# Attention output projection placed inside the second feed-forward, one token tile ahead

## The edit

The two functions of the last two stages become one, `out_ffn`. It projects the four blocks of the first tile, normalises them, and then runs the four feed-forward tiles; during the slices 1 to 5 of a tile it puts in the transposes and the products of the next tile's four blocks, one per slice. The sum x2 stays in one of two buffers on chip, so its store and both reloads fall away. The hidden products now have two banks of PSUM instead of four; two are used for the transposes and the products of the projection. The loops over tiles are unrolled. In the first feed-forward, VectorE's wait for the row scales (`row_back`) moves from the end of the first tile's pass to the operation that reads them.

```diff
@@ ffn() is removed; in ffn_project(), vector engine
             def signs(z, u):
                 if u == V:
+                    dve.wait_ge(q.row_back, 16)
                     dve.wait_ge(mm_ready, UNITS * z + u + 1)
...
             main(0, None, True)
-            dve.wait_ge(q.row_back, 16)
             with dve.Fori(0, NT - 2) as z:
...
@@ output_projection() is removed and out_ffn() added
+def out_ffn(nc, sem, W, attn_out, src, dst, o_scratch):
...
+        pb = lambda n: c.enter_context(nc.psum_tensor(f"o_{n}", [P, TT], F32))
+        up_bank, y_bank, x_bank = [pb(f"up{w}") for w in range(2)], [pb(f"y{s}") for s in range(SUB)], [pb(f"x{i}") for i in range(2)]
+        xin, xres = W["xin"], [W["xres"], sb("xres1", [P, SUB, D], F32)]
...
+        TURN_O, STATS_AT, NORM_AT = 1, 7, 9
...
+            def load_rows(t):
+                if t > 0:
+                    sp.wait_ge(o_turned, SUB * t)
+                    sp.dma_start(ain[:, :, :], tile(attn_out, t)).then_inc(ain_ready, 16)
+                if t >= 2:
+                    sp.wait_ge(out_stored, 16 * (t - 1))
+                sp.dma_start(xres[t % 2][:, :, :], tile(src, t)).then_inc(res_ready, 16)
+
+            load_rows(0)
             sp.dma_start(o_sign.rearrange("p k d -> p (k d)").bitcast(F32), o_scratch).then_inc(o_ready, 16)
+            load_rows(1)
+            for t in range(NT - 1):
+                sp.wait_ge(y_done, SUB * (t + 1))
+                sp.dma_start(tile(dst, t), xres[t % 2][:, :, :]).then_inc(out_stored, 16)
+                if t + 2 < NT:
+                    load_rows(t + 2)
...
+            for t in range(NT):
                 for s in range(SUB):
+                    k = SUB * t + s
+                    pool.wait_ge(signs_ready, k + 1)
+                    nc.gpsimd.tensor_tensor(fin[k % 2][:, :], fin[k % 2][:, :], neg[k % 2][:, :], ALU.add).then_inc(pool_cleaned, 1)
+                    pool.wait_ge(cleaned, k + 1)
+                    pool.wait_ge(res_ready, 16 * (t + 1))
+                    nc.gpsimd.tensor_tensor(xres[t % 2][:, s, :], fin[k % 2][:, :], xres[t % 2][:, s, :], ALU.add).then_inc(added, 1)
+                chain.enter(t * RSTD_LINKS)
+                pool.wait_ge(stats_ready, t + 1)
+                pool.sem_inc(chain.apart, 1)
+                rstd_on_pool(nc, chain, mv, ve, rstd, tmp, W["neg_half"], rstd_ready, XGAIN)
...
+            def signs(k):
+                dve.wait_ge(mm_ready, k + 1)
+                if k >= 2:
+                    dve.wait_ge(cleaned, k - 1)
+                nc.vector.tensor_tensor(raw[k % 2][:, :], x_bank[1][:, :], W["vo_scale"][:, KVD:], ALU.mult).then_inc(scaled, 1)
+                dve.wait_ge(scaled, k + 1)
+                if k >= 2:
+                    dve.wait_ge(added, k - 1)
+                split_by_sign(nc, raw[k % 2][:, :], fin[k % 2][:, :], neg[k % 2][:, :], signs_ready)
+                mask_finite(nc, raw[k % 2][:, :], mask[k % 2][:, :], mask_ready)
+
+            def keep_finite(k):
+                dve.wait_ge(pool_cleaned, k + 1)
+                dve.wait_ge(mask_ready, k + 1)
                 dve.sem_inc(chain.apart, 1)
+                nc.vector.copy_predicated(fin[k % 2][:, :], mask[k % 2][:, :], raw[k % 2][:, :]).then_inc(cleaned, 1)
...
+            def stats_of(t):
+                dve.wait_ge(added, SUB * (t + 1))
+                chain.enter(t * SUB)
+                layernorm_stats(nc, dve, chain, xres[t % 2], stats, mv, stats_ready)
...
+            def normalise(t):
+                dve.wait_ge(rstd_ready, t + 1)
+                if t > 0:
+                    dve.wait_ge(turned, SUB * t)
                 for s in range(SUB):
+                    last = nc.vector.tensor_scalar(xin[:, s, :], xres[t % 2][:, s, :], mv[:, s, 0:1], rstd[:, s:s + 1],
+                                                   ALU.subtract, ALU.mult)
+                last.then_inc(xn_ready, 1)
...
+            def main(t):
+                for m in range(HC):
+                    s = m - TURN_O - 1
+                    k = SUB * (t + 1) + s
+                    if t + 1 < NT and 0 <= s < SUB:
+                        attn_low(k)
+                    if t + 1 < NT and 0 <= s - 1 < SUB:
+                        signs(k - 1)
+                    hidden(t, m)
+                    if t + 1 < NT and 0 <= s - 1 < SUB:
+                        keep_finite(k - 1)
+                    hidden_low(t, m)
+                    if t + 1 < NT and m == STATS_AT:
+                        stats_of(t + 1)
+                    if t + 1 < NT and m == NORM_AT:
+                        normalise(t + 1)
+                if t + 1 < NT:
+                    xT_low(t + 1)
+                dve.wait_ge(down_done, HC * (t + 1))
+                for s in range(SUB):
+                    nc.vector.scalar_tensor_tensor(xres[t % 2][:, s, :], y_bank[s][:, :], 0.5, xres[t % 2][:, s, :],
+                                                   ALU.mult, ALU.add).then_inc(y_done, 1)
...
+            attn_low(0)
+            for k in range(SUB):
+                if k + 1 < SUB:
+                    attn_low(k + 1)
+                signs(k)
+                if k > 0:
+                    keep_finite(k - 1)
+            keep_finite(SUB - 1)
+            stats_of(0)
+            normalise(0)
+            xT_low(0)
+            for t in range(NT):
+                main(t)
...
+            def main(t):
+                for m in range(HC):
+                    s = m - TURN_O - 1
+                    if t + 1 < NT and 0 <= s < SUB:
+                        attn_high(SUB * (t + 1) + s)
+                    silu(t, m)
+                    hidden_high(t, m)
+                if t + 1 < NT:
+                    xT_high(t + 1)
...
+            def attn_turn(k):
+                t, s = k // SUB, k % SUB
+                if t > 0:
+                    pe.wait_ge(ain_ready, 16 * t)
+                if k > 0:
+                    pe.wait_ge(o_lo_done, k)
+                rows_in = ain if t > 0 else xin
+                for i in range(DC):
+                    last = nc.tensor.transpose(x_bank[0][:, i * P:(i + 1) * P], rows_in[:, s, i * P:(i + 1) * P], W["ident"][:, :])
+                last.then_inc(o_turned, 1)
+
+            def attn_project(k):
+                pe.wait_ge(o_lo_done, k + 1)
+                if k % SUB > 0:
+                    pe.wait_ge(scaled, k)
+                for i in range(DC):
+                    for j, at in enumerate((aT_hi, aT_lo)):
+                        last = nc.tensor.matmul(x_bank[1][:, :], at[k % 2][:, i, :], o_sign[:, i, :],
+                                                start=(i == 0 and j == 0), stop=(i == DC - 1 and j == 1))
+                last.then_inc(mm_ready, 1)
+
+            def turn(t, s):
+                if s == 0:
+                    pe.wait_ge(xn_ready, t + 1)
+                    pe.wait_ge(o_lo_done, SUB * (t + 1))
+                if s == 1:
+                    pe.wait_ge(scaled, SUB * (t + 1))
+                if s >= 2:
+                    pe.wait_ge(xT_lo_done, SUB * t + s - 1)
                 for k in range(DC):
+                    last = nc.tensor.transpose(x_bank[s % 2][:, k * P:(k + 1) * P], xin[:, s, k * P:(k + 1) * P], W["ident"][:, :])
                 last.then_inc(turned, 1)
 
+            def up(t, m):
+                n, c0 = rows(m), t * HC + m
+                cols = slice(m * P, m * P + n)
+                for w in range(2):
+                    if c0 > 0:
+                        pe.wait_ge((a_read, b_read)[w], c0)
...
+                    last.then_inc((a_ready, b_ready)[w], 1)
+
+            def down(t, m):
+                n, c0 = rows(m), t * HC + m
+                if m == 0 and t > 0:
+                    pe.wait_ge(y_done, SUB * t)
+                pe.wait_ge(h_lo_done, c0 + 1)
...
+            def main(t):
+                pe.wait_ge(xT_lo_done, SUB * (t + 1))
+                up(t, 0)
+                for m in range(1, HC - 1):
+                    up(t, m)
+                    down(t, m - 1)
+                    if t + 1 < NT:
+                        s = m - TURN_O - 1
+                        if 0 <= s < SUB:
+                            attn_project(SUB * (t + 1) + s)
+                        if 0 <= s + 1 < SUB:
+                            attn_turn(SUB * (t + 1) + s + 1)
+                up(t, HC - 1)
+                if t + 1 < NT:
+                    turn(t + 1, 0)
+                    turn(t + 1, 1)
+                down(t, HC - 2)
+                if t + 1 < NT:
+                    turn(t + 1, 2)
+                    turn(t + 1, 3)
+                down(t, HC - 1)
+
+            pe.wait_ge(W["first_rows"], 16)
+            attn_turn(0)
             pe.wait_ge(o_ready, 16)
+            for k in range(SUB):
+                if k + 1 < SUB:
+                    attn_turn(k + 1)
+                attn_project(k)
+            for s in range(SUB):
+                turn(0, s)
+            for t in range(NT):
+                main(t)
...
```

(243 more changed lines are left out.)

89 lines of the change are left out of this document (25 added, 64 removed).

## What the kernel has to compute

```python
def bitnet_linear(x, weight, scale_param):
    s = jnp.maximum(jnp.mean(jnp.abs(weight), axis=1), 1e-08)
    binary_w = jnp.sign(weight / s[:, None])
    y = jnp.einsum('bsi,oi->bso', x, binary_w) * (s * scale_param)[None, None, :]
    return jnp.nan_to_num(y, nan=0.0, posinf=1000000.0, neginf=-1000000.0)
...
a = jnp.einsum('bsd,hd->bsh', x, W1)
b = jnp.einsum('bsd,hd->bsh', x, W3)
h = jax.nn.silu(a) * b
ffn = jnp.einsum('bsh,dh->bsd', h, W2)
...
x = x + 0.5 * ffn(layernorm(x))
x = x + attn(layernorm(x))          # ends in bitnet_linear(out, o_weight, o_scale)
x = x + 0.5 * ffn(layernorm(x))
```

## Where the time went without the edit

| | us |
|---|---|
| median of three runs | 1733.05 |
| profiled execution | 1731.17 |
| its span in the trace | 1729.3 |
| TensorE busy, whole span | 1606.0 (93%) |
| VectorE busy | 1052.0 (61%) |
| ScalarE busy | 809.5 (47%) |
| GpSimd busy | 184.2 (11%) |
| from 1272.5 to 1364.5 us: TensorE, VectorE, GpSimd busy in 92.0 us | 50.36, 70.65, 50.39 |

### One profiled run, no edit

How to read it: one execution, slowest core, us unless ns; L and a number is a source line. 1 busy time by engine, 2 the same in 40 slices (tenths; PEclk the granted TensorE clock), 3 DMA queues, 4 the chain that set the end, 5 groups by cost and what they waited for, 6 DMA issues and landing times. The chain is left out here.

```text
span 1729.3 us, 24540 instructions
## 1 busy us (share of the span) xinstructions
PE 1606.0 (93%) x8186; PEld 745.6 (43%) x8268; DVE 1052.0 (61%) x1434; ACT 809.5 (47%) x1443; POOL 184.2 (11%) x198
## 2 busy tenths in 40 slices
PE   2998999999879999999999999999976599999998
PEld 1665565565413333333333333333234356555555
DVE  6564445443578888888888888888639422223212
ACT  2552222323137777777777777777741112121111
POOL 3122211202100002210000000000017200000000
PEclk9999999999869999999999999999989699999999
DMA  4221112122101101111111011110126201010000
GB/s 127 63 71 57 44 41 81 49 67 71 46 1 27 33 17 51 52 33 45 34 28 30 22 29 32 32 32 24 32 80 199 92 1 63 10 35 38 24 25 25
DMA packets 84391, 80.51 MB, mean 47 GB/s; under 512 B 31648, under 2 KB 62560, under 8 KB 83936
## 3 DMA queue, kind: packets, MB, share of 16 engines
q1 hardware_dynamic: 84320, 79.57, 15.1%
HBM read 51.35 MB, written 27.79 MB: 46 GB/s over the span
## 5 line engine op out<-in xcount | busy, mean ns | idle before, releaser
L1419 DVE TENSOR_REDUCE at_negmax<-at_max 128x1 f32<-128x1024 f32 x512 | 608.9, 1215 | 123.9 <-PE at_max L1627 118.8
L1553 ACT ACTIVATE at_prob<-at_s 128x512 f32<-128x512 f32 x990 | 538.4, 597 | 196.9 <-PE at_s L1658 179.4
L1658 PE MATMUL at_s<-deq 128*128 128x512 bf16 x910 | 289.6, 385 | 9.7 <-ACT at_prob L1553 4.3
L1627 PE MATMUL at_max<-deq 96*128 96x512 bf16 x1024 | 277.8, 391 | 16.7 <-DVE at_negmax L1419 10.9
L1668 PE MATMUL at_o<-at_prob,vst 128*32 128x512 f32 x2048 | 273.6, 606 | 6.6 <-issue 2.4
L1658 PEld LDWEIGHTS at_s<-deq 128*128 128x128 bf16 x990 | 81.8, 97 | 307.6 <-ACT at_prob L1553 275.2
L509 DVE SCALAR_TENSOR_TENSOR ffn_h<-ffn_up,up_scale,ffn_sil 128x512 f32<-128x512 f32 (+1 forms) x44 | 33.0, 751 | 227.4 <-ACT ffn_sil L546 227.4
L1627 PEld LDWEIGHTS at_max<-deq 96*128 96x128 bf16 x1024 | 97.4, 98 | 149.3 <-DVE at_negmax L1419 50.9
L1126 PE MATMUL f_up<-f_xT_hi,up_hi 128*128 128x512 f16 (+1 forms) x352 | 134.1, 381 | 4.7 <-DVE f_h L913 4.7
L578 PE MATMUL ffn_up<-ffn_xT_hi,up_hi 128*128 128x512 f16 (+1 forms) x352 | 134.8, 383 | 1.4 <-DVE ffn_xT_lo L499 1.4
L546 ACT ACTIVATE ffn_sil<-ffn_up,up_scale 128x512 f32<-128x512 f32 (+1 forms) x44 | 30.3, 688 | 225.9 <-PE ffn_up L578 225.9
(11 more groups left out here) (208 smaller groups left out, 1800.8 us busy)
## 6 DMA issues: line engine op xcount, KB each, us to landing
deq<-qparts SPq DMA_DIRECT2D x192, 64.0 KB, 2.2
qparts<-f_parts SPq DMA_DIRECT2D x12, 384.0 KB, 2.6
xin<-in_x SPq DMA_DIRECT2D x4, 1024.0 KB, 7.2
xres<-in_x SPq DMA_DIRECT2D x4, 1024.0 KB, 5.3
x<-xres SPq DMA_DIRECT2D x4, 1024.0 KB, 4.7
attn_out<-at_out SPq DMA_DIRECT2D x16, 256.0 KB, 2.6
op_res<-x SPq DMA_DIRECT2D x16, 256.0 KB, 2.8
x<-op_res SPq DMA_DIRECT2D x16, 256.0 KB, 2.0
```

Of the source, the lines that this page charges most:

```text
L1419: nc.vector.tensor_reduce(negmax[half][:, col:col + 1], max_bank[j % 2][:, :], AX.X, ALU.max, negate=True).then_inc(max_read, 1)
L1553: nc.scalar.activation(prob[n % 2][:, h, :], bank_of(s, wide), ACT.Exp).then_inc(exp_done, 1)
L1627: last = nc.tensor.matmul(max_bank[j % 2][:, half * TT:(half + 1) * TT], qst[i][0:SROWS, t // SUB, h, t % SUB * P:(t % SUB + 1) * P], kst[ ...
L1658: nc.tensor.matmul(bank_of(s, wide), kst[i][:, kt * P:(kt + 1) * P], qst[i][:, half, h, :], start=True, stop=True).then_inc(s_ready, 1)
```

## Timing with the edit

Run time went down by 1.6%.

| | before | after |
|---|---|---|
| median, us | 1731.82 (1730.52 to 1733.72) | 1703.70 (1702.42 to 1704.51) |
| ratio after to before, 95% interval | | 0.9839 (0.9823 to 0.9855) |
| profiled execution, its span, us | 1731.17, 1729.3 | 1704.49, 1702.6 |

The change makes the kernel 28 us faster.

What follows compares the result with a forecast made beforehand. VectorE was taken to pace the projection and TensorE alone to bound the feed-forward: 1733 us - 43 saved + 30 added to TensorE - 4.7 for the moved wait = about 1715 us, range 1704 to 1728 us.

Steps and rivals of the forecast that it cites:

- About 43 us saved ahead of the feed-forward: Projection stage: twelve of 16 blocks leave the path, 48.4 us less about 5 us given back, saving about 43 us.
- 48.4 us for twelve blocks: Projection stage: twelve blocks at VectorE's pace of 4.03 us each leave the path, 48.4 us.
- 5 us given back: Ahead of the feed-forward: sign weights queue behind a 1 MB load, GpSimd works in turn, statistics start late; about 5 us lost.
- About 30 us added to TensorE: Feed-forward: twelve blocks become work for TensorE, which has no idle time, adding about 30 us in all.
- 12 blocks of 2.6 us: Feed-forward: each block's eight products and four short transposes, at 0.217 us each, cost TensorE at most 2.6 us.
- About 4.7 us from the moved wait: First feed-forward: the wait idled TensorE for 4.67 us; its new place is long behind the load's landing, saving about 4.7 us.
- VectorE would not be felt inside the tiles: Feed-forward tiles: VectorE's 4.03 us per block fit beside a slice of some 8 us, so little waiting for it.
- the rival of the prediction with some 1763 us: Feed-forward slices: TensorE waits out VectorE's block work in all twelve, adding 48 us, about 1763 us; slower had chance 0.07.
- The saved store and the two reloads of the residual sum: Projection to feed-forward: removed store, reloads and stage boundary were taken as within the estimate of about 43 us saved.

## Review

### Why the prediction was right in kind and just outside its range

The main cause of the measured outcome: twelve of the sixteen row blocks of the output projection no longer run in a stage of their own at VectorE's pace, but beside the feed-forward, where each costs only TensorE's time for it. The stretch ahead of the feed-forward fell from 91.41 to 45.19 us, and the feed-forward grew from 364.70 to 390.44 us: 20.5 us net. The other 6 us are a wait of VectorE in the first feed-forward, moved to where its data is read. With all sixteen blocks projected ahead, but the rest of the change kept, the two stretches together took 456.1 us, as before the change (453.1 us in another profile of the same two stages), and the kernel took 0.9968 of the time before, against 0.9839.

The mechanism was forecast as it happened: VectorE paces the projection, TensorE paces the feed-forward, and a block moved there costs TensorE's time. The forecast of 1715 us, from 1733 - 43 + 30 - 4.7, failed by the sizes of its three terms, which all erred to the same side. The step that failed most is the price of the work added to TensorE.

- "About 43 us saved ahead of the feed-forward": measured 46.2 us. It was put together from 48.4 us for twelve blocks less 5 us given back. Both parts were too small, and so they partly cancelled. The 4.03 us for a block were read from two neighbouring blocks. From the first to the last scaled block it was 64.1 us before (fifteen gaps of 4.27 us on average, the statistics of the first tile among them) and is 10.0 us (three gaps of 3.35 us), so 54.0 us went. Given back were 3.4 us ahead of the first scaled block, where TensorE now waits 7.33 us for the sign weights instead of 2.9 us, and 4.4 us behind the last one, where cleaning, addition, statistics and normalisation follow one another.
- "About 30 us added to TensorE": measured 25.7 us, the largest miss. It was priced at 12 blocks of 2.6 us. The price of a product held (eight in 1.8 us), but the four transposes of a block were taken as four matmuls of 0.217 us and take 0.44 us together. A block costs 2.24 us where a slice is compared with one without; the three tiles with blocks are 9.0 us longer each, 27.0 us in all, and the ends of the stretch give 1.3 us back, in part because the granted clock at its start was 0.50 for 4.4 us before and for about 3 us after.
- "About 4.7 us from the moved wait": measured 6.2 us in the trace of the changed kernel; the move alone took 6.9 us off the time (interval 4.2 to 9.5). The step counted only TensorE's idle time and put the clock behind it at nothing. The granted clock fell to 0.50 behind that gap (0.66 on average over 5 us), the matmuls there came 0.43 us apart instead of 0.216 us, and so the gap cost 6.5 us in the trace. With the wait moved, and the gap gone, the clock was 1.00 there.

The three misses, 3.2 + 4.3 + 1.5 us, are 9 us together. The range allowed 11 us below the forecast, but two small parts came on top. The forecast started from a time before of 1733 us, and the runs beside the changed kernel gave 1731.82 us. And the medians lie 28.1 us apart, the two profiled executions, from which the terms are measured, 26.7 us.

That VectorE would not be felt inside the tiles was right: ten more operations on VectorE for each block raised its busy time in a tile from 37.74 to 55.11 us and left the tile at 98.6 us. So the rival of the prediction with some 1763 us, in which TensorE waits out VectorE's work in each of the twelve slices, did not occur. Leaving out half the products of these blocks took 11.0 us from the stretch, 0.91 us for four matmuls; what a block costs there is TensorE's time and nothing else that was found.

The saved store and the two reloads of the residual sum were counted within the 43 us. No gain of theirs is seen: with them saved, but the blocks projected ahead, the stretch up to the feed-forward was 94.1 us, not shorter than the 91.4 us before. Before the change no idle time of VectorE in the two stretches ended with a load or a store, so they ran beside other work, all but the last store. GpSimd's last addition ended at 1356.79 us and the transposes of the feed-forward began at 1359.55 us, and in these 2.76 us no engine computed (busy time by stretch: the length, then the busy time and count of TensorE, its weight loads, VectorE, ScalarE and GpSimd, the granted clock, the DMA share and GB/s):

```profile
1356.79:1359.55 2.76, 0.00 (x1) 0.03 (x1) 0.00 (x0) 0.00 (x0) 0.00 (x1) 0.50 0.24 95
```

That pause went with the stage boundary, but the statistics of the first tile, which had begun ahead of the last block, now follow it, and the end of the stretch grew by the 4.4 us named above.

### What to carry to other kernels

Work of a stage that one engine paces can be put beside a stage that another engine fills; it then costs what the full engine takes for it (here 2.24 us a block instead of some 4), and the stage shrinks to the part that must come first. Price the added work by its kind: a short transpose is not a long matmul. A wait at the end of a loop pass that belongs to an operation far behind costs its idle time (here 4.67 us) and, where TensorE falls idle with it, the slow matmuls after it (here about 1.5 us).

### What the runs showed of the hardware

The copy under a mask on VectorE took 1.55 to 1.60 us in fourteen of the sixteen blocks of the projection stage before the change (0.73 and 0.74 us in the last two) and 0.71 to 0.77 us after it, for the same shape. The timelines show why; first VectorE and GpSimd before:

```profile
1342.12 1.55 DVE L1899 COPY_PREDICATED op_fin<-op_neg,op_raw 128x512 f32<-128x512 int32 x1 [0.16 <-DVE op_neg L637]
...
1341.71 1.38 POOL L1858 TENSOR_TENSOR op_fin<-op_fin,op_neg 128x512 f32<-128x512 f32 x1 [0.94 <-DVE op_neg L632]
```

Then after, where the copy falls between GpSimd's operations and another operation of VectorE meets one:

```profile
1288.80 0.71 DVE L1652 COPY_PREDICATED o_fin<-o_mask,o_raw 128x512 f32<-128x512 int32 x1
1286.77 1.43 DVE L418 TENSOR_SCALAR o_fin<-o_raw 128x512 f32<-128x512 f32 x1 [0.28 <-POOL xres L1622]
...
1286.63 1.29 POOL L1619 TENSOR_TENSOR o_fin<-o_fin,o_neg 128x512 f32<-128x512 f32 x1
```

The copy that began at 1342.12 us ended 0.58 us behind GpSimd's addition, and the clipping at 1286.77 us, 0.43 us long elsewhere, ended 0.28 us behind one: these operations of VectorE end shortly behind GpSimd's, as if they had waited for it. The Trainium skill has a rule for this in "SBUF — State Buffer", section "Who interferes with whom": VectorE and GpSimd share a pair of ports, and where an operation of VectorE needs that pair, the engine that issues first holds it for its whole instruction and the other is blocked. The traces agree with it for these two operations. Not every operation of VectorE was held up: the four statistics operations from 1343.58 us on took 2.45 us together, beside GpSimd's addition of 1343.05 to 1344.77 us, and 2.47 us in the changed kernel, with GpSimd idle. The wait moves with the order of the work and does not go by itself. With all sixteen blocks ahead and GpSimd's operations strictly in turn, the copies took 0.71 us and most of the clippings 1.43 us, and the pace was 4.19 us a block.
